# Fewer units for the summing matmuls of a 31-tap dynamic convolution: VectorE adds pairs, GpSimd groups by four

### What does this kernel compute?

```python
avg = jnp.cumsum(x, axis=1) / jnp.arange(1, l + 1)[None, :, None]          # x: (8, 512, 128)
ci = avg.reshape(b, l, H, d).transpose(0, 2, 1, 3).reshape(b * H, l, d)     # H = 16, d = 8
pc = ci @ W_pe + b_pe
dyn, gate = (pc[..., :K], pc[..., K:])                                      # K = 31
w = jax.nn.softmax(stt + jax.nn.sigmoid(gate) * dyn, axis=-1)
w = jnp.where(t_idx + k_idx - (K - 1) >= 0, w, 0)
padded = jnp.pad(ci, ((0, 0), (K - 1, 0), (0, 0)))
for kk in range(K):
    out = out + w[:, :, kk:kk + 1] * padded[:, kk:kk + l, :]
v = out @ W_fc.T + residual
```

### What was edited?

GpSimd makes three units of four products (twelve products as before, nine adds in place of eight). VectorE adds four pairs of neighbouring products of a batch in place, in four further instructions, and a pair counts as one unit. TensorE sums 15 + 3 = 18 units of a batch in place of 19 + 4 = 23. The place of the units in TensorE's list changes: three single units of VectorE now follow the last unit of GpSimd, where one did. A buffer of a pair's second product comes free with the add, the others with their matmul.

```diff
--- before.py
+++ after.py
@@ -137,7 +137,7 @@
         cvs = view(o + 2 * L, L)
         cvT = view(o + 3 * L, L)
         o += 4 * L
-        NV, NU, PT = 7, 3, 3
+        NV, NU, PT = 7, 3, 4
         prodv = view(o, NV, L)
         o += NV * L
         prodp = view(o, NU, L)
@@ -161,6 +161,13 @@
         v_taps = [(k, c) for c, (lo, n) in enumerate(CHUNKS) for k in range(lo + n - 1, lo - 1, -1)]
         assert len(v_taps) == NDVE and NPOOL % PT == 0
         NPU = NPOOL // PT
+        PAIRS = (3, 7, 10, 14)
+        unit_of, NVU = [], 0
+        for i in range(NDVE):
+            if i - 1 not in PAIRS:
+                NVU += 1
+            unit_of.append(NVU - 1)
+        taps_of = [[i for i in range(NDVE) if unit_of[i] == u] for u in range(NVU)]
 
         turned = signal("turned")
         scanned = signal("scanned")
@@ -181,6 +188,7 @@
         e_inv = signal("e_inv")
         w_ready = signal("w_ready")
         vprod = signal("vprod")
+        pair_ready = signal("pair_ready")
         pool_step = signal("pool_step")
         pprod = signal("pprod")
         summed_v = signal("summed_v")
@@ -193,10 +201,11 @@
         res_ready = signal("res_ready")
 
 
-        PE_ORDER = "F1 v v v F2 G0 v B1 v G1 v B2 v H0 G2 v p v H1 G3 v v p H2 v v v H3 v p v v v p v".split()
-        DVE_ORDER = "t scan t t scale t t t pr0 t t t t pr1 res mx0 t pr2 t t t mx1 t pr3 t t mx2 t mx3 t quant sum".split()
+        PE_ORDER = "F1 v v v F2 G0 v B1 v G1 B2 v H0 G2 v p v H1 G3 v p H2 v v H3 v p v v v".split()
+        DVE_ORDER = "t scan t t scale t t + t pr0 t t t + t pr1 res mx0 t pr2 t + t t mx1 t pr3 t + t mx2 t mx3 t quant sum".split()
         ACT_ORDER = "w1 rows sig0 cvT en0 w2 sig1 en1 sig2 en2 sig3 en3 exp0 exp1 exp2 exp3 w0 xn".split()
-        assert PE_ORDER.count("v") == DVE_ORDER.count("t") == NDVE and PE_ORDER.count("p") == NPU and PE_ORDER[-1] == "v"
+        assert PE_ORDER.count("v") == NVU and DVE_ORDER.count("t") == NDVE and PE_ORDER.count("p") == NPU and PE_ORDER[-1] == "v"
+        assert DVE_ORDER.count("+") == len(PAIRS)
 
         def window(b, k):
             return ciw[:, b % 2].rearrange("p i x -> p (i x)")[:, (k + 2) * D:(k + 2 + TPB) * D].rearrange("p (x d) -> p x d", d=HD)
@@ -1321,9 +1330,14 @@
                     elif kind in "vp":
                         last = at_ == len(PE_ORDER) - 1
                         if kind == "v":
+                            vb, u = divmod(vn, NVU)
                             vn += 1
-                            pe.wait_ge(vprod.sem, vprod.at(vn))
-                            src = prodv[:, (vn - 1) % NV, :]
+                            n = NDVE * vb + taps_of[u][0]
+                            if taps_of[u][0] in PAIRS:
+                                pe.wait_ge(pair_ready.sem, pair_ready.at(len(PAIRS) * vb + PAIRS.index(taps_of[u][0]) + 1))
+                            else:
+                                pe.wait_ge(vprod.sem, vprod.at(n + 1))
+                            src = prodv[:, n % NV, :]
                         else:
                             pn += 1
                             pe.wait_ge(pprod.sem, pprod.at(pn))
@@ -1752,12 +1766,20 @@
                     dve.wait_ge(w_ready.sem, w_ready.at(q + 1))
                 if n >= NV:
                     cb, ci = divmod(n - NV, NDVE)
-                    if ci == NDVE - 1:
+                    if ci - 1 in PAIRS:
+                        dve.wait_ge(pair_ready.sem, pair_ready.at(len(PAIRS) * cb + PAIRS.index(ci - 1) + 1))
+                    elif unit_of[ci] == NVU - 1:
                         dve.wait_ge(conv_sum.sem, conv_sum.at(cb + 1))
                     else:
-                        dve.wait_ge(summed_v.sem, summed_v.at(cb * (NDVE - 1) + ci + 1))
+                        dve.wait_ge(summed_v.sem, summed_v.at(cb * (NVU - 1) + unit_of[ci] + 1))
                 nc.vector.tensor_tensor(by_heads(prodv[:, n % NV, :]), window(b, k),
                                         bank[WB[q % 2]][:, (k - lo) * HT:(k - lo + 1) * HT].unsqueeze(2).to_broadcast([P, HT, HD]), ALU.mult).then_inc(vprod.sem, vprod.unit)
+
+            def pair(b, i):
+                n = NDVE * b + i
+                dve.wait_ge(vprod.sem, vprod.at(n + 1))
+                first, second = prodv[:, (n - 1) % NV, :], prodv[:, n % NV, :]
+                nc.vector.tensor_tensor(first, first, second, ALU.add).then_inc(pair_ready.sem, pair_ready.unit)
 
             scan(0)
             for g in range(NG):
@@ -1765,6 +1787,7 @@
                 if g:
                     less_maximum(0, g - 1)
             less_maximum(0, NG - 1)
+            made_pairs = 0
             for b in range(NB):
                 more, i = b + 1 < NB, 0
                 for what in DVE_ORDER:
@@ -1772,6 +1795,9 @@
                     if kind == "t":
                         tap(b, i)
                         i += 1
+                    elif kind == "+":
+                        pair(b, PAIRS[made_pairs % len(PAIRS)] + 1)
+                        made_pairs += 1
                     elif kind == "scan" and more:
                         scan(b + 1)
                     elif kind == "scale" and b:
```

### What does the profiler show before the change?

How to read it: one execution, slowest core, us unless ns; L and a number is a source line. 1 busy time by engine, 2 the same in 40 slices (tenths; PEclk the granted TensorE clock), 3 DMA queues, 4 the chain that set the end, 5 groups by cost and what they waited for, 6 DMA issues and landing times.

```text
span 1602.0 us, 16950 instructions
## 1 busy us (share of the span) xinstructions
PE 1212.2 (76%) x4825; PEld 710.6 (44%) x4825; DVE 973.7 (61%) x2040; ACT 440.5 (27%) x833; POOL 506.4 (32%) x455
## 2 busy tenths in 40 slices
PE   1699988952655464499999889999989872877881
PEld 0244444421324442255555555555465551555651
DVE  5477787766567789666666556667645654222214
ACT  1444443334321122212211321211232321323230
POOL 3377767761224424700000000000002554242432
PEclk9799999885886787599999999999999995898995
DMA  4221211100000000400007200000000113333204
GB/s 120 61 63 59 66 55 51 51 0 1 0 0 0 0 0 27 157 14 20 20 20 297 95 7 20 13 21 19 2 12 30 56 53 99 93 84 88 76 22 169
DMA packets 58848, 81.76 MB, mean 51 GB/s; under 512 B 7285, under 2 KB 33287, under 8 KB 58282
## 3 DMA queue, kind: packets, MB, share of 16 engines
q1 hardware_dynamic: 54121, 72.56, 14.3%
q0 software_dynamic: 4672, 8.55, 1.7%
HBM read 33.77 MB, written 31.99 MB: 41 GB/s over the span
## 4 chain that ended last, share of the span: by engine, by line
PE 54%; DVE 16%; SPq 8%; issue 8%; DMA 6%; ACT 4%; POOL 3%; another core or an unknown queue 1%; DVEq 1%; POOLq 0%; ACTq 0%
PE bank L1443 42%; SPq L693 8%; DMA arena<-arena 5%; PE bank L1333 3%; PE bank L1478 2%; DVE arena L622 2%; PE bank L1371 1%; POOL arena L908 1%; DVE arena L1903 1%; PE bank L1372 1%; PE bank L1420 1%; DVE q_small L600 1%; DVE X L1796 1%; DVE arena L624 1%; POOL arena L870 1%
## 5 line engine op out<-in xcount | busy, mean ns | idle before, releaser
L1443 PE MATMUL bank<-arena 128*128 128x128 f32 (+4 forms) x1516 | 410.3, 407 | 40.6 <-issue 18.5
L1443 PEld LDWEIGHTS bank<-arena 128*128 128x128 f32 (+1 forms) x1516 | 211.4, 194 | 137.5 <-issue 88.3
L1333 PE MATMUL bank<-arena,ident 128*128 128x512 f32 x368 | 183.4, 634 | 28.4 <-DVE arena L1759 27.2
L969 POOL IOTA arena<- 128x32 f32 x1 | 0.2, 206 | 510.3 <-DVE ttt_val_w L2004 510.3
L870 POOL TENSOR_TENSOR arena<-arena 128x512 f32<-128x512 f32 x96 | 108.9, 1161 | 86.0 <-issue 55.0
L1001 POOL DMA_INDIRECT expert_out_scratch<-arena x80 | 79.8, 998 | 149.6 <-DVE arena L2199 127.5
L1942 DVE TENSOR_TENSOR arena<-bank,arena 128x512 f32<-128x512 f32 x64 | 44.3, 692 | 134.5 <-ACT arena L1159 134.5
L1333 PEld LDWEIGHTS bank<-arena,ident 128*128 128x128 f32 x368 | 70.1, 201 | 110.8 <-issue 66.0
L1759 DVE TENSOR_TENSOR arena<-arena,bank 128x512 f32<-128x512 f32 x152 | 96.7, 678 | 27.1 <-DMA arena<-arena 26.4
L1237 ACT ACTIVATE arena<-bank,b_s 128x410 f32<-128x410 f32 (+1 forms) x96 | 56.3, 603 | 102.5 <-PE bank L1443 82.8
L877 POOL TENSOR_TENSOR arena<-arena 128x512 f32<-128x512 f32 x64 | 81.4, 1271 | 5.0
(11 more groups left out here) (318 smaller groups left out, 2198.0 us busy)
## 6 DMA issues: line engine op xcount, KB each, us to landing
arena<-expert_in_scratch SPq DMA_DIRECT2D x16, 580.5 KB
expert_in_scratch<-arena SPq DMA_DIRECT2D x4, 1225.5 KB
expert_in_scratch<-arena SPq DMA_DIRECT2D x5, 967.5 KB
arena<-kT_scratch SPq DMA_DIRECT2D x16, 256.0 KB, 2.6
arena<-k_scratch SPq DMA_DIRECT2D x16, 256.0 KB, 2.7
arena<-in_L_ffn_W_dram SPq DMA_DIRECT2D x16, 256.0 KB
arena<-expert_out_scratch SPq DMA_DIRECT2D x8, 512.0 KB, 7.0
expert_out_scratch<-arena SPq DMA_DIRECT2D x4, 896.0 KB
```

The lines of the kernel that those rows point to most:

```text
L1333: m = nc.tensor.matmul(bank[ACC[b % 2]][:], ident[:], src, start=first, stop=last)
L1443: return nc.tensor.matmul(out_, lhsT, rhs, start=start, stop=stop)
```

### How fast was the old version?

| | |
|---|---|
| time, median of 3 runs | 1599.25 us (1598.79 to 1600.83) |
| profiled execution, own time | 1603.72 us |
| its span | 1602.0 us |
| busy over the span: PE / DVE / ACT / POOL | 1212.2 / 973.7 / 440.5 / 506.4 us |
| mean granted TensorE clock of the span | 0.884 |
| summing matmuls (L1333), 368 records, first and last start | 65.0 and 338.5 us |
| stretch 206 to 241 us, busy PE / DVE / ACT / POOL | 31.11 / 28.20 / 15.54 / 26.37 us |
| stretch 312 to 340 us (last batch), busy PE / DVE / ACT / POOL | 25.36 / 17.14 / 1.33 / 24.79 us |

### What was predicted before the run?

It took the loop through ScalarE's row copy (29.2 of 34.75 us) to bound seven batches and GpSimd to end the last. 1.3 + 1.7 + 2.5 + 1 = +6.5 us gave 1605.5 us, range 1601 to 1610.

### Did it help?

The edit hardly moved the run time (+0.42%).

The changed kernel takes 1606.39 us (median of 34 runs, 1596.57 to 1616.07) against 1599.01 us before (34 runs, 1591.09 to 1608.31). The ratio is 1.0042 with a 95% interval of 1.0029 to 1.0055: the change makes the kernel slower by 0.42%, which is 6.7 us (the two medians themselves lie 7.4 us apart).

A forecast was written before the change was run, and what follows sets the result against it.

The forecast's parts named there:

- the 3.5 us that it gave to the clock: TensorE at half clock: +2.5 us on the four units ending the last batch, +1 us at the batch starts.
- floor: End of the last batch: at least +3.0 us, from GpSimd's one add more (1.3 us) and TensorE's later sums (1.7 us).
- The five units saved: TensorE's sums: 0.86 us each, 4.3 us a batch, off the path in seven of eight batches; TensorE merely idles longer.
- GpSimd's ninth add: Last batch, where GpSimd sets the end: one add more costs 1.3 us.
- VectorE's pair adds: VectorE's batch: four adds of about 0.68 us, 2.7 us, fit into its idle time and waits; net about zero.
- Two more singles behind GpSimd's last unit: End of the last batch: TensorE sums four units instead of two, 1.7 us more at the full clock.
- Half clock on these four units: End of the last batch: TensorE stands several us before GpSimd's last unit, so four units at about half clock, +2.5 us.
- the up to 1 us in the transposes behind: TensorE's transposes behind the last batch: up to 1 us more from the lower clock.
- Lower clock at the batch starts: Batch starts: lower TensorE clock in one more batch and a little earlier in others, +1 us.

The follow-up runs named there:

- second pair of traces: The kernel before and the changed kernel each run once more without edits, for a second trace; the changed kernel's second ratio was 1.0024 (1.0003 to 1.0046).

### Why was the prediction right, and which of its terms were not?

The forecast was 1605.5 us, slower; 1606.4 us was measured. The direction and the place of the main loss were right. That the sum, +6.5 us, came so close to the measured 6.7 us is in part luck: 3.0 us of its terms were found as forecast, 1.7 us were missing from it, and the 3.5 us that it gave to the clock were not found as such.

The words used here: the last batch runs from GpSimd's first product to VectorE's scaling of the finished sum. A turn stage runs from GpSimd's first product of a batch to the end of ScalarE's row copy for the next one; in it TensorE sums three single products of VectorE and turns the next rows back. A copy stage is what follows, until the shifted copies have landed.

**Main cause: the last batch is 4.8 us longer.** It takes 31.0 us in place of 26.3, in a second pair of traces 32.7 in place of 27.6, and with matmuls against zeros added to TensorE's list in both kernels 31.5 in place of 26.3. Nothing behind it hides it: TensorE's next work starts 45.19 us behind the scaling in both kernels. The prediction's floor for it was 3.0 us. The seven turn stages together give about 2 us of it back.

**The five units saved bring nothing: right.** The prediction said that the period hangs on the row copies and not on TensorE's sums. The seven copy stages take 203.1 us before and 202.3 after, and the seven turn stages 45.4 and 43.5 us (44.1 and 42.1 in the second pair). With five sums of each batch narrowed to 64 columns, about 3.8 us less for TensorE, and all else as before, the kernel got slower, 1.0030.

**GpSimd's ninth add, forecast at 1.3 us: right, but 1.7 us beside it were missing.** GpSimd's last batch grew by 3.0 us, from 24.2 to 27.2. With units of four and no pair adds it took 25.5 us, so the add is the 1.3 us. The other 1.7 us, which the prediction put at nothing, come from VectorE's pair adds: when these read their second operand from PSUM, GpSimd took 25.5 us again.

**VectorE's pair adds, forecast at 0.68 us each and 2.7 us a batch: wrong price.** The row used for it was of an instruction with one operand in PSUM. The pair add has both in SBUF and took 1.39 us in the median, up to 1.73, and 0.69 us in every case with one operand in PSUM. Such an add and GpSimd's instructions hold each other up. The Trainium skill (SBUF — State Buffer, "Who interferes with whom") says that a VectorE instruction with two SBUF inputs contends with a GpSimd instruction that reads SBUF; by that rule, the traces agree. VectorE's waits took most of the longer adds; at two batch starts it came after the copies, by 0.3 us and by 1.4 us (235.2 and 236.59 us).

**Two more singles behind GpSimd's last unit, +1.7 us: right.** 3.70 us against 1.98 at full clock. With GpSimd's last unit moved two places later in TensorE's list the last batch fell by 1.7 us to 29.3.

**Half clock on these four units, +2.5 us: a possible case, not an added cost of that size.** One trace had them at full clock (3.70 us), the second at about half for most (5.40 us), but there the two units of before were slow as well (3.36 us). The difference between the kernels is 1.7 us in one pair and 2.0 in the other. Nor was the up to 1 us in the transposes behind seen: they start as long after the scaling as before.

**Lower clock at the batch starts, +1 us: not seen in the change's own traces.** The turn stages came out 2 us shorter in both pairs. From the second batch on TensorE stood at most 2.7 us before the first single, where before it stood 2.4 to 3.9. In two of the seven stages of each trace the last units of the batch before, in part at half clock, were not summed until after the copies had landed; those stages took 5.9 to 6.9 us. The clock decided the variants instead. Pair adds that read PSUM (and so left the second product of each pair out) took 1.7 us from GpSimd's last batch, and GpSimd's last unit later in the list took 1.7 us from the sums behind it. The ratios stayed at 1.0050 and 1.0043 all the same: TensorE then stood 3.7 us or more before each of these batches, and the turn stages rose to 48.7 and 47.7 us. That this is the clock is shown by the kernel before: two matmuls against zeros ahead of each batch took its turn stages from 45.4 to 39.5 us and its time to 0.9965.

**What stays open.** The three parts of the convolution add up to +2.0 us in the first pair of traces and +3.4 in the second. The first series of runs gave +6.7 us (4.6 to 8.8 by its interval), the second 0.24%, 3.8 us (0.5 to 7.4). So the traces fit the second and leave some 3 to 5 us of the first without a place. Both traced executions of the changed kernel were faster than its mean run (spans of 1600.0 and 1600.5 us against means of 1603.9 and 1602.8). The rest may be clock in the ordinary executions, whose mean granted clock was 0.882 against 0.888 in a series of runs of before. That is not shown: no trace caught one, and the pair adds alone had 0.883 and measured 1.0008. What one trace says of the whole span is little: the convolution starts at 64.4 and 60.4 us in the two traces of before and at 61.0 and 62.9 in those of the changed kernel.

### What carries over to other kernels?

Where the steady state hangs on something else (here copies of 29 us in a period of 35), look at the last pass of the loop: an in-order list that puts units of one engine behind the last unit of the slowest producer pays for each of them there. Before moving an f32 add to VectorE beside a busy GpSimd, price it with both operands in SBUF and charge GpSimd as well. When TensorE is not the bound but sits in a short stage on the path, how long it stands before that stage matters more than how much it has to do: shorten that stand, and judge a variant by the stage.

### What did the runs show of the hardware that was not expected?

- Useless matmuls made a kernel faster. Two matmuls of 512 columns against zeros in each batch brought the kernel before to 0.9965 (0.9946 to 0.9984) and its mean granted clock from 0.886 to 0.892.
- TensorE's clock at a batch start went with how long it had stood, from the second batch on and where the first tap came no more than 0.3 us after the copies. After 0.6 to 1.1 us the turn stage took 5.4 to 5.7 us at full clock (2.4 GHz). After 1.2 to 2.3 us it took 5.4 to 5.6 us in six stages and 6.5 in one, after 2.4 to 3.1 us 5.4 us in some and 6.1 to 7.1 in most, after 3.3 us and more 6.0 to 7.6 us, with units of 0.86 us stretched towards 1.7 at half clock (1.2 GHz). The Trainium skill (TensorE: Matmul & The Clock Gate, "What's actually happening") gives these two clocks for an idle and a busy TensorE; the traces agree. The last stand does not settle the clock alone: in the changed kernel stands of 2.1 and then 1.3 to 1.6 us came before the last four units of six batches, and these ran at full clock in four of them and at half clock in two.
- The same f32 add of 128 x 512 on VectorE took 0.69 us with one operand in PSUM and 0.69 to 1.73 us with both in SBUF beside GpSimd, whose products of 1.16 us stretched to as much as 1.65.
